# AdaLN block with a decayed linear attention and eight experts: TensorE's chunk program without a loop, the expert stage with GpSimd written out and the output bias on VectorE

## What was changed

TensorE's program calls `slots` with `written_out=True`, so that all its slots stand as separate code with constants for counts and addresses; the other engines keep their loop. In the expert stage GpSimd's program is written out for all tiles. The offsets of a gather or scatter are then a column of `token_rows` with a constant address, and the copy to `token_row` ahead of each gather, with the wait for it, is gone. The matmul of the ones row and b2 is left out; b2 is loaded into all 128 partitions, and VectorE adds the expert's part of it, at an address from a register, in an operation of its own before the multiplication by gb. TensorE's and VectorE's programs of the expert stage stay loops.

```diff
@@ -100,7 +100,7 @@
         wq_sb, wk_sb, wvo_sb, wg_sb = (sb(f"w{n}_sb", [P, H * P]) for n in ("q", "k", "vo", "g"))
         w1_sb = sb("w1_sb", [P, E * EXPERT_W])
         w2_sb = sb("w2_sb", [P, E * FC * D])
-        b2_sb = sb("b2_sb", [1, E * D])
+        b2_sb = sb("b2_sb", [P, E * D])
         gate_w_sb = sb("gate_w_sb", [P, E])
         gate_b_sb = sb("gate_b_sb", [P, E])
         ident_sb = sb("ident_sb", [P, P])
@@ -273,9 +272,8 @@
         plan_ready = sem("plan_ready")
         expert_row_ready = sem("expert_row_ready")
         token_rows_ready = sem("token_rows_ready")
-        token_row_ready = sem("token_row_ready")
-        tile_w1_ready, tile_h_ready, tile_hid_ready, gated_ready, tile_out_ready = (
-            sem(f"{n}_ready") for n in ("tile_w1", "tile_h", "tile_hid", "gated", "tile_out"))
+        tile_w1_ready, tile_h_ready, tile_hid_ready, biased_ready, gated_ready, tile_out_ready = (
+            sem(f"{n}_ready") for n in ("tile_w1", "tile_h", "tile_hid", "biased", "gated", "tile_out"))
         state_ready = sem("state_ready")
         dve_step = sem("dve_step")
@@ -326,8 +324,12 @@
             pairs = t_prods[par][:, at:at + n].rearrange("p (n two) -> p two n", two=2)
             return pairs.unsqueeze(3).broadcast_to((P, 2, n // 2, m))
 
-        def slots(engine, slot):
-
+        def slots(engine, slot, written_out=False):
+
+            if written_out:
+                for i in range(FIRST, LAST + 1):
+                    slot(i, i % 2)
+                return
             for i in range(FIRST, LOOP[0]):
                 slot(i, i % 2)
             with engine.Fori(LOOP[0] // 2, LOOP[1] // 2) as n:
@@ -377,7 +379,7 @@
                      (vs[0][:, :], wv), (k_tok[:, :], wo),
                      (levels_sb[:, :, :], level_masks.rearrange("p (l c) -> p l c", l=NEAR)[:, :, 0:P // 2]),
                      (diag_sb[:, :], diag_mask[:, 0:P]), (gate_w_sb[:, :], gate_w),
-                     (gate_b_sb[:, :], gate_b), (desc_sb[:, :], descending), (b2_sb[:, :], b2),
+                     (gate_b_sb[:, :], gate_b), (desc_sb[:, :], descending), (b2_sb[:, :], b2.broadcast_to((P, E * D))),
                      (before_sb[:, :], before), (earlier_sb[:, :, :].rearrange("p a b -> p (a b)"), earlier),
                      (thresholds_sb[:, :], thresholds), (region_sb[:, :], region), (tile_no_sb[:, :], tile_no),
                      (row_numbers_sb[:, :], row_numbers), (spare_sb[:, :], spare_numbers)]
@@ -648,14 +650,12 @@
                     expert = pe.value_load(expert_row[0:1, bass.ds(n - 2, 1)], min_val=0, max_val=E - 1)
                     pe.wait_ge(tile_hid_ready, n - 1)
                     if third(n - 2):
-                        pe.wait_ge(gated_ready, n - 3)
+                        pe.wait_ge(biased_ready, n - 3)
                     to = bank_out[r % 2][:, 0:D]
                     for f in range(FC):
-                        mm(to, hid[r % 2][:, f, :], w2_sb[:, bass.ds(expert * (FC * D) + f * D, D)],
-                           start=(f == 0), stop=False)
-                    mm(to, ones_sb[0:1, :], b2_sb[:, bass.ds(expert * D, D)], start=False,
-                       stop=True).then_inc(tile_y_done, 1)
-
+                        last = mm(to, hid[r % 2][:, f, :], w2_sb[:, bass.ds(expert * (FC * D) + f * D, D)],
+                                  start=(f == 0), stop=(f == FC - 1))
+                    last.then_inc(tile_y_done, 1)
 
             pe.wait_ge(weights_in, 16 * NW)
             pe.wait_ge(setup_dve, 1)
@@ -687,7 +687,7 @@
                 last = mm(to[:, at:at + P], head(o_sb, h), head(k_tok, h), start=True, stop=True)
             last.then_inc(setup_pe, 1)
             pe.wait_ge(setup_dve, 16)
-            slots(pe, slot)
+            slots(pe, slot, written_out=True)
 
             pe.wait_ge(plan_ready, 1)
             pe.wait_ge(ranks_taken, NCHUNK)
@@ -897,27 +897,23 @@
                                                   offset(slot_no[:, 0:1]), chunk_rows[:, 0:1],
                                                   None)).then_inc(slots_stored, 16)
 
-            def gather(n, r):
-
-                if not isinstance(n, int) or n >= RING:
+            def gather(n):
+
+                r = n % RING
+                if n >= RING:
                     pool.wait_ge(tile_stored[r], turns(n - RING))
-                hold(nc.gpsimd.tensor_copy(token_row[r][:, :], token_rows[:, bass.ds(n, 1)])).then_inc(token_row_ready, 1)
-                pool.wait_ge(token_row_ready, n + 1)
                 hold(nc.gpsimd.indirect_dma_start(ring[r][:, 0:3 * D], None, rows[:, :],
-                                                  offset(token_row[r][:, 0:1]))).then_inc(tile_in[r], 16)
+                                                  offset(token_rows[:, n:n + 1]))).then_inc(tile_in[r], 16)
 
             last_row = pool.to_reg(B * T - 1)
 
-            def tile_step(n, r):
-                if live(n):
-                    gather(n + AHEAD, (r + AHEAD) % RING)
-                if live(n - 2):
-
-                    b = (r - 2) % RING
-                    pool.wait_ge(tile_out_ready, n - 1)
-                    hold(nc.gpsimd.indirect_dma_start(out[:, :, :].rearrange("b t d -> (b t) d"),
-                                                      offset(token_row[b][:, 0:1]), ring[b][:, 3 * D:4 * D], None,
-                                                      bounds_check=last_row, oob_is_err=False)).then_inc(tile_stored[b], 16)
+            def scatter(n):
+
+                r = n % RING
+                pool.wait_ge(tile_out_ready, n + 1)
+                hold(nc.gpsimd.indirect_dma_start(out[:, :, :].rearrange("b t d -> (b t) d"),
+                                                  offset(token_rows[:, n:n + 1]), ring[r][:, 3 * D:4 * D], None,
+                                                  bounds_check=last_row, oob_is_err=False)).then_inc(tile_stored[r], 16)
 
             def slot(i, turn):
                 for what, lag, *n in POOL_ORDER:
@@ -957,8 +953,13 @@
             pool.wait_ge(rows_stored, 32 * NCHUNK)
             pool.wait_ge(update_done, NCHUNK * G)
             for n in range(AHEAD):
-                gather(n, n)
-            tiles(pool, tile_step)
+                gather(n)
+            for n in range(TILES):
+                gather(n + AHEAD)
+                if n >= 2:
+                    scatter(n - 2)
+            for n in (TILES - 2, TILES - 1):
+                scatter(n)
             for n in range(TILES - RING, TILES):
                 pool.wait_ge(tile_stored[n % RING], turns(n))
             for n in range(TILES, TILES + AHEAD):
@@ -1192,10 +1193,14 @@
                 if live(n - 2):
 
                     row = ring[(r - 2) % RING]
+                    expert = dve.value_load(expert_row[0:1, bass.ds(n - 2, 1)], min_val=0, max_val=E - 1)
                     dve.wait_ge(tile_y_done, n - 1)
                     if third(n - 2):
                         dve.wait_ge(tile_out_ready, n - 3)
-                    v.tensor_tensor(gated[r % 2][:, :], bank_out[r % 2][:, 0:D], row[:, 2 * D:3 * D],
+                    v.tensor_tensor(biased[r % 2][:, :], bank_out[r % 2][:, 0:D], b2_sb[:, bass.ds(expert * D, D)],
+                                    ALU.add).then_inc(biased_ready, 1)
+                    dve.wait_ge(biased_ready, n - 1)
+                    v.tensor_tensor(gated[r % 2][:, :], biased[r % 2][:, :], row[:, 2 * D:3 * D],
                                     ALU.mult).then_inc(gated_ready, 1)
                     dve.wait_ge(gated_ready, n - 1)
                     v.tensor_tensor(row[:, 3 * D:4 * D], gated[r % 2][:, :], row[:, D:2 * D],
```

More of the change, by code:

```diff
@@ L193, in adaln_gla_moe @@
         token_rows = sb("token_rows", [P, TILES + AHEAD], I32)
-        token_row = [sb(f"token_row{n}", [P, 1], I32) for n in range(RING)]
         ring = [buf[:, at:at + 4 * D] for buf in (*alphas, *qks) for at in (0, 4 * D)]
         tile_w1 = [buf[:, 0:EXPERT_W] for buf in kds]
-        tile_h, gated = ([o_sb[:, at + n * P:at + (n + 1) * P] for n in range(2)] for at in (0, 2 * P))
+        tile_h, gated, biased = ([o_sb[:, at + n * P:at + (n + 1) * P] for n in range(2)] for at in (0, 2 * P, 4 * P))
         hid = [q_sq[:, n * F:(n + 1) * F].rearrange("p (f t) -> p f t", f=FC) for n in range(2)]
```

## The computation

```python
h = _layernorm(x) * (1 + ca) + sa
q = _l2norm(h @ Wq); k = _l2norm(h @ Wk)          # 8 heads of 128
v = h @ Wv; alpha = sigmoid(h @ Wg)
for each token t:                                 # the scan of the reference
    S = alpha_t[..., None] * S + k_t[..., None] * v_t[..., None, :]
    o_t = einsum('bhkv,bhk->bhv', S, q_t)
x = x + ga * (o @ Wo)
h = _layernorm(x) * (1 + cb) + sb
e = argmax(h @ Wg_ffn + bg)                       # one expert of eight for each token
y = relu(h @ W1[e] + b1[e]) @ W2[e] + b2[e]       # 128 -> 512 -> 128
x = x + gb * y
```

## Baseline

| | |
|---|---|
| median of three runs | 1880.01 us (1876.61 to 1881.11) |
| the profiled execution | 1871.9 us, span 1870.1 us |
| granted TensorE clock, mean of the span | 0.959 |
| TensorE matmul busy | 1617.8 us (87%) |
| VectorE / ScalarE / GpSimd busy | 1248.1 / 1063.8 / 793.0 us |
| instruction queue q8 | 317 packets, 5.19 MB |
| TensorE busy, 500 to 1000 us | 449.42 us, clock 1.00 |
| TensorE busy, 1750 to 1800 us | 39.62 us, clock 1.00 |
| first and last transpose L575 (one per chunk, 64 in all) | 56.8 and 1553.3 us |
| TensorE from one tile's transpose L634 to the next | 2.46 us from 1717.25 us, 4.53 us from 1706.12 us |

### Profiler output for the unedited kernel

One profiled execution on the slowest core, in us unless ns is written; L12 is line 12 of the kernel. 1 busy time (PEld: TensorE's weight loads), 2 busy tenths in 40 slices (PEclk: granted clock), 3 DMA queues, 4 the chain that ended last, 5 costly groups with the idle time before them and its releaser, 6 DMA issues. The chain is left out here.

```text
span 1870.1 us, 86763 instructions
## 1 busy us (share of the span) xinstructions
PE 1617.8 (87%) x34560; PEld 1422.8 (76%) x34561; DVE 1248.1 (67%) x3660; ACT 1063.8 (57%) x2859; POOL 793.0 (42%) x747
## 2 busy tenths in 40 slices
PE   2799899989998888888899989999999998588786
PEld 2688778778877777777778878888888887477675
DVE  3487777777777777777777777777777777322222
ACT  0366566656655666656666666666566665355543
POOL 2144344444433443334444334444444444466665
PEclk9799999999999999999999999999999999798999
DMA  5000000000000000000000000000000000122222
GB/s 185 6 18 18 18 17 16 18 17 18 13 18 16 17 18 18 18 18 17 18 18 18 17 18 16 18 18 18 17 18 18 17 18 14 45 79 76 77 72 62
DMA packets 50509, 53.83 MB, mean 29 GB/s; under 512 B 10701, under 2 KB 43991, under 8 KB 49666
## 3 DMA queue, kind: packets, MB, share of 16 engines
q1 hardware_dynamic: 40994, 29.49, 5.0%
q0 software_dynamic: 9184, 19.03, 3.5%
HBM read 31.18 MB, written 17.83 MB: 26 GB/s over the span
## 5 line engine op out<-in xcount | busy, mean ns | idle before, releaser
L1043 DVE TENSOR_TENSOR qk<-qk,t_prod 128x1024 f32<-128x1024 f32 x384 | 472.4, 1230 | 196.4 <-PE bank_l L525 94.5
L896 POOL DMA_INDIRECT slots_table<-chunk_rows,slot_no x64 | 86.3, 1348 | 579.9 <-DVE slot_no L1159 579.9
L525 PE MATMUL bank_l<-qk 128*32 128x32 f32 x16384 | 193.6, 189 | 10.9 <-DVE qk L1043 8.2
L525 PEld LDWEIGHTS bank_l<-qk 128*32 128x32 f32 x16384 | 166.6, 110 | 46.6 <-issue 22.9
L860 POOL TENSOR_TENSOR rstd<-var_eps,minus_half 128x1 f32<-128x1 f32 x128 | 128.0, 1011 | 173.1 <-DVE var_eps L987 173.1
L881 POOL TENSOR_TENSOR o_pairs<-o_sb 128x512 f32<-128x512 f32 x64 | 115.9, 1811 | 185.3 <-ACT o_sb L711 185.3
L711 ACT ACTIVATE o_sb<-bank_h,rq_norm 128x128 f32<-128x128 f32 x256 | 73.2, 369 | 170.3 <-PE bank_h L559 170.3
L439 PE MATMUL bank_q<-h_t,wq_sb 128*128 128x128 f32 x1024 | 143.6, 284 | 0.5 <-ACT h_t L711 0.5
L711 ACT ACTIVATE scores<-bank_l 32x256 f32<-32x256 f32 (+1 forms) x256 | 95.6, 373 | 76.6 <-PE bank_l L533 74.3
L711 ACT ACTIVATE o_sb<-bank_y,rq_norm 128x128 f32<-128x128 f32 x256 | 73.2, 369 | 113.3 <-PE bank_y L559 113.3
L439 PE MATMUL bank_a<-h_t,wg_sb 128*128 128x128 f32 x1024 | 137.0, 277 | 0.0
(11 more groups left out here) (205 smaller groups left out, 4141.8 us busy)
## 6 DMA issues: line engine op xcount, KB each, us to landing
rows<-h_x SPq DMA_DIRECT2D x64, 128.0 KB, 1.7
x_next<-x SPq DMA_DIRECT2D x64, 64.0 KB, 1.8
x_res<-x SPq DMA_DIRECT2D x64, 64.0 KB, 1.8
rows<-mod_rows SPq DMA_DIRECT2D x64, 64.0 KB, 1.6
w_sb<-w SPq DMA_DIRECT2D x2, 1032.0 KB, 7.2
w_sb<-w SPq DMA_DIRECT2D x2, 1024.0 KB, 9.6
slots_table<-chunk_rows,slot_no POOLq DMA_INDIRECT x64, 3.9
alpha<-rows,token_row POOLq DMA_INDIRECT x39, 3.1
```

The lines of the kernel that those rows point to most:

```text
L525: last = mm(to[at, h * n:(h + 1) * n], k[:, at], moving, start=True, stop=True)
L896: hold(nc.gpsimd.indirect_dma_start(slots_table[:, :].rearrange("r (p one) -> (r p) one", one=1), offset(slot_no[:, 0:1]), chunk_rows[:, 0:1],
L1043: v.tensor_tensor(both_of, both_of, side_products(par, m), ALU.mult).then_inc(queries_ready[l], 1)
```

## Forecast, written ahead of the run

The prediction took TensorE to bound the chunk stage and GpSimd to pace the expert stage: 1880 - 100 (chunk slots written out) - 43 (quicker expert tiles) = 1737 us, range 1705 to 1790.

## Timing with the edit

New time over old: 0.907, so faster.

The changed kernel takes 1704.99 us (median of 8 runs, 1702.72 to 1708.66) against 1880.23 us for the kernel before on the same chip: a ratio of 0.907 (95% interval 0.906 to 0.9085), 175 us less.

A forecast was written before the change was run, and what follows sets the result against it.

The forecast's parts named there:

- two terms: The forecast's two gains: 100 us from TensorE's written-out chunk slots and 43 us from GpSimd's written-out expert tiles.
- two discounts: Chunk stage: 3.4 us a pair taken instead of 3.98; expert stage: 0.6 us a tile taken, from 3.34 to 2.62 expected.
- The chunk stage: TensorE bounds it; written out, 29 pairs of slots would each save 3.98 us, 115 us in all, taken as 100 us.
- the slow first load of one turn: TensorE's chunk loop: the second slot's first weight loads take 0.97 instead of 0.55 us, from the jump back.
- VectorE's jump: Chunk stage: VectorE keeps its loop with little slack, so part of its hidden jump back surfaces; 3.4 us a pair, 100 us.
- The expert stage: GpSimd sets the pace at 3.34 us a tile; without copy and wait 2.62; 0.6 us taken for 72 tiles, 43 us.
- TensorE at half clock: Expert stage: TensorE needs 4.53 us a tile at half clock, against 2.46 at full clock, and falls behind.
- The way to slower: TensorE's straight chunk code fed no faster than after the jump: 25.6 us a slot, 107 us more, 1944 us; slower 0.03.
- the code read: TensorE's instruction queue: code read grows little, since it already moves 5.19 MB, about TensorE's whole stream again and again.
- the 100: Chunk-stage gain in us from writing out TensorE's slots, 3.4 us for each pair of slots.
- the 43: Expert-stage gain in us from GpSimd's quicker tiles, 0.6 us for 72 tiles.

## Afterwards

### Why the prediction was right, and two terms too small

**The cause.** TensorE sets the time of the chunk stage, and its loop of two slots a turn cost it 3.8 us at each of 29 turns. With TensorE's chunk program alone written out the kernel took 1776.5 us against 1891.0 (114.5 us less). GpSimd sets the time of the expert stage, and the copy of the offsets with its wait lay in every tile: with GpSimd's expert program alone written out, the copy gone, the kernel took 1835.6 us (55.4 us less). With the bias alone moved to VectorE it took 1891.2 us, no change. With the first two together and the bias left on TensorE it took 0.909 of the time of before (0.907 to 0.912), where the whole change takes 0.907 (0.906 to 0.9085). So the gain comes from TensorE's chunk program and GpSimd's expert program, about two to one, and the bias brings nothing that could be measured.

**How near it came.** The forecast was 1737 us, in a range of 1705 to 1790. The median of 1704.99 us stands at the very end of that range, and single executions, 1702.7 to 1708.7 us, fall on both sides of it. The direction was right, and so was what sets the time in each stage; that the range still reaches to the measured time is in part luck, as its two discounts were too large.

**The chunk stage: the place was right.** The prediction took the slots that are written out ahead of the loop as what straight code needs, 21.8 us each, and so priced a turn at 3.98 us, 115 us in all. Between the first and the last chunk the change saved 110.6 us. The greater part of it is the jump back and the code behind it, not the register arithmetic. With four slots a turn, 15 jumps fewer and nearly the same registers, the kernel took 50.3 us less, 3.35 us a jump; 29 x 3.35 = 97 of the 111 us. The interval of that run leaves 84 to 114 us for the jumps, and the idle time of a jump was longer in it (3.21 to 5.08 us, against 3.05 to 3.85 with two slots a turn), so the split is an estimate. The rest, up to 0.24 us a slot, goes with counts and addresses in registers. The idle times before the matmuls with an address in `state` point that way: they were 0.45 and 0.33 us in the loop of two slots, 0.36 and 0.32 in the loop of four, and are 0.20 and 0.07 in straight code. The jump shows in three places: 3.16 us of idle time where 0.76 stands otherwise, slower or later loads just behind it (a first load of 0.97 instead of 0.55 us in 12 of 28 jumps, 0.5 to 1.4 us of idle time about 3 us further on in 13), and 317 packets of code read where straight code reads 271. The prediction took the slow first load of one turn for that of all; its sum did not use it.

The Trainium skill (Runtime: NRT & Kernel Launch, section Instruction fetch mechanics) says that code is prefetched strictly in sequence, in blocks of 16 KiB, and that a taken branch whose target lies outside the current window makes the engine wait for a fetch. The traces agree: packets of 16.4 KB, one to two more of them for each jump, and an idle time at the jump that is gone in straight code. That this idle time is a wait for code is the reading that fits; no view shows the wait itself.

**The step that failed: VectorE's jump was to surface in full.** The prediction took 0.58 us a turn off (100 us instead of 115), since VectorE keeps its loop and has little slack where TensorE jumps. In the changed kernel two slots take 43.36 us, no more than two of the written-out slots before the loop, and the slots do not alternate in length. When VectorE's program was written out as well, the kernel took 0.902 of the time of before, about 9 us less than the changed one, where 17 us had been taken off. In the traces the stretch from the first to the last chunk became 5.9 us shorter, 116.5 us in all below that of before, though on another chip: the 115 us are near what both programs written out bring. VectorE's loop does cost something, then, but as a little lateness in many slots (from 200 to 1300 us TensorE waited 30 times for `h_x`, a quarter of a microsecond each, and then no more) and not as a jump at every second one. Whether its jumps or its registers make it late is open.

**The expert stage: the pace was right, the discount wrong.** GpSimd set the pace at 3.34 us a tile. Between a scatter's end and the next gather lay 1.02 us, the copy of the offsets with its wait, and 0.30 us are left. The prediction expected 2.62 us a tile, and it is 2.59. It then counted only 0.6 us for each tile, 43 us in all, in fear that TensorE at half clock (4.53 us a tile) would become the limit; first to last scatter fell by 55.5 us. That tile had a granted clock of 0.50. In the changed kernel only the first tiles come at a lower clock, 0.50 from 1495 to 1510 us; from 1520 to 1690 us it is 1.00. First the tile of before, then that stretch of the changed kernel (us, then PE, PEld, DVE, ACT, POOL, then granted clock, DMA share and GB/s):

```profile
1706.12:1710.65 4.53, 4.53 (x20) 4.09 (x19) 0.79 (x3) 1.77 (x5) 3.21 (x4) 0.50 0.19 58
```

```profile
1520.00:1690.00 170.00, 147.73 (x1117) 132.02 (x1116) 71.58 (x261) 116.02 (x328) 130.10 (x132) 1.00 0.33 100
```

So a tile at half clock did not come up once the stage ran, and whether it would have held GpSimd up was not put to the test. At full clock TensorE did not hold GpSimd up even with the bias matmul kept, when it showed as busy for 99.2 of 100 us.

**The way to slower did not come.** Straight code could have been fed no faster than the code at a jump, 25.6 us for the slot across it and 1944 us in the end. The slots stay at 21.6 to 21.8 us in most places and at 22.0 us in the mean. The prediction also held that the code read would grow a little; it fell from 5.19 to 4.44 MB.

**Where the 32 us lie** between the forecast of 1737 us and the 1705 measured: the chunks brought 10.6 us more than the 100, the scatters 12.5 us more than the 43, and 2 us lie elsewhere behind the chunks. The other 7 us are no term of the sum: the medians are 175 us apart and the profiled executions 167.

### What to carry to other kernels

When an engine that sets the pace runs a loop with a long body, compare a turn of the loop with the same work in written-out code of the same trace: the difference is what writing it out can bring. Here 110.6 of the 115 us read in this way were saved, though the other engines kept their loops. Look for an "issue" idle time that is long at every n-th repetition of one instruction and short at the others, and for packets of the instruction queue beyond those of straight code; if the program must stay short, fewer jumps bring a part: 14 turns instead of 29 brought 50 of 114 us. Work taken off an engine that only looks full brings nothing while another engine's period stays: with TensorE at 99% busy, the 2.59 us of GpSimd set the expert stage with the bias matmul and without it.

### What the runs showed of the hardware

- With half the jumps, each had more idle time: 3.21 to 5.08 us before the first load of a turn of four slots, 3.9 us in the mean, and 3.05 to 3.85 us in a turn of two, 3.3 us in the mean. Why is open.
- Straight code is not wholly even. In the changed kernel most slots take 21.6 to 22 us, but 9 of the 58 that were the loop take 22.8 to 24.9 (514.50 to 537.41 us; 356.34 to 380.15 us). In the second of these TensorE is idle on "issue" twice for about 1 us in the middle of the slot:

```profile
368.70 0.74 PEld L569 LDWEIGHTS bank_h<-v,k_tok 128*128 128x128 f32 x6 [0.91 <-issue]
...
371.44 0.66 PEld L527 LDWEIGHTS bank_l<-qk 128*32 128x32 f32 x64 [0.99 <-issue]
```

  No run was made to tell whether this is code that came late.
- A gather by an indirect DMA takes its offsets from one column of a tile of 75 columns as well as from a tile of one column: 0.97 us of GpSimd's time (0.99 before), and 3.0 to 3.1 us to landing (3.1 before).
